# Fixed narrow target windows for the four chunks of an edge group

## The diff under test

The group's window is 21 columns, and each chunk gets 13 of them at a fixed offset (0, 1, 4 and 8). The key becomes source block times 13 plus the distance from the chunk's own first column, so `key1h` has 130 columns per chunk, and the twelve products of a group write 10 pieces of 13 columns, 21 apart, into the bank. The addition into A takes 21 columns. The distances are made by four subtractions in place of one before the loop. The general path, which the flag guards, uses windows of 13 likewise.

```diff
-    GC, WIN = 4, 22
+    GC, SW, SUB = 4, 13, (0, 1, 4, 8)
+    WIN = SUB[-1] + SW
...
-    KEYS = T * WIN
+    KEYS = T * SW
...
-            def products(ps, slot):
+            def products(to, slot):
                 for j in range(GC):
                     for part in range(3):
-                        last = mm(ps[:, 0:KEYS], src_w[:, slot, j, part, :], key1h[:, slot, j, :],
-                                  start=(j == 0 and part == 0), stop=(j == GC - 1 and part == 2))
+                        last = mm(to(j), src_w[:, slot, j, part, :], key1h[:, slot, j, :].rearrange("p (b w) -> p b w", w=SW),
+                                  start=(j == 0 and part == 0), stop=(j == GC - 1 and part == 2), skip_group_check=True)
                 return last
+
+            def sub_window(ps):
+                window = ps[:, 0:T * WIN].rearrange("p (b w) -> p b w", w=WIN)
+                return lambda j: window[:, :, SUB[j]:SUB[j] + SW]
...
-                products(bank[s % PSR], s % RING).then_inc(grp_out, 1)
+                products(sub_window(bank[s % PSR]), s % RING).then_inc(grp_out, 1)
...
-            step(v.tensor_scalar(rel[:], dst_f[:], dst_f[:, 0:1], None, ALU.subtract))
+            for j in range(GC):
+                here = slice(j * P, (j + 1) * P)
+                last = v.tensor_scalar(rel[:, here], dst_f[:, here], dst_f[:, 0:1], float(SUB[j]), ALU.subtract, ALU.subtract)
+            step(last)
...
-            step(v.scalar_tensor_tensor(out=key_f[:], in0=blk_f[:], scalar=float(WIN), in1=rel[:], op0=ALU.mult, op1=ALU.add))
+            step(v.scalar_tensor_tensor(out=key_f[:], in0=blk_f[:], scalar=float(SW), in1=rel[:], op0=ALU.mult, op1=ALU.add))
...
-                v.tensor_tensor(win, win, bank[s % PSR][0:TP, 0:KEYS].rearrange("p (b w) -> p b w", b=T), ALU.add).then_inc(A_step, 1)
+                v.tensor_tensor(win, win, bank[s % PSR][0:TP, 0:T * WIN].rearrange("p (b w) -> p b w", b=T), ALU.add).then_inc(A_step, 1)
```

More of the change, by code:

```diff
@@ L76, in gps_layer @@
     assert GPI % RING == 0 and GPI % PSR == 0 and G == FULL + 1 and 0 < TAIL and KEYS % 2 == 0
-    NWIN = -(-N // WIN)
-    AW = max(NWIN * WIN, N + WIN)
+    NWIN = -(-N // SW)
+    AW = max(NWIN * SW, N + WIN)
+    assert len(SUB) == GC and all(b <= a + SW for a, b in zip(SUB, SUB[1:])) and T * WIN <= 512
     SLOTS = 188
@@ L174, in gps_layer @@
         key1h = graph("key1h", [P, RING, GC, KEYS], BF16)
-        h_lo_at = graph.at
-        H_lo = graph("H_lo", [TP, T, D], F32R)
         first = Region(nc, shared)
@@ L217, in gps_layer @@
         xn2T = second("xn2T", [P, KD, TP])
-        assert second.at <= h_lo_at
+        h_lo_at = max(graph.at, second.at)
+        H_lo = Region(nc, h_lo_at)("H_lo", [TP, T, D], F32R)
         moe = Region(nc, keep.at)
@@ L610, in _ @@
                     pe.wait_ge(gen_step, n * GEN_STEPS + 8)
-                    products(bank[0], 0).then_inc(gen_out, 1)
+                    products(lambda j: bank[0][:, 0:KEYS].rearrange("p (b w) -> p b w", w=SW), 0).then_inc(gen_out, 1)
             PKT, PMM = bank[4], (bank[5], bank[1])
@@ L1068, in _ @@
             step(v.tensor_scalar(inside[:], rel[:], 0.0, None, ALU.is_ge))
-            step(v.scalar_tensor_tensor(out=inside[:], in0=rel[:], scalar=float(WIN), in1=inside[:], op0=ALU.is_lt, op1=ALU.mult))
+            step(v.scalar_tensor_tensor(out=inside[:], in0=rel[:], scalar=float(SW), in1=inside[:], op0=ALU.is_lt, op1=ALU.mult))
             v.tensor_reduce(n_in[:], inside[:], AX_X, ALU.add)
-            step(v.scalar_tensor_tensor(out=key_f[:], in0=blk_f[:], scalar=float(WIN), in1=rel[:], op0=ALU.mult, op1=ALU.add))
+            step(v.scalar_tensor_tensor(out=key_f[:], in0=blk_f[:], scalar=float(SW), in1=rel[:], op0=ALU.mult, op1=ALU.add))
             step(v.scalar_tensor_tensor(out=key_f[:], in0=key_f[:], scalar=1.0, in1=inside[:], op0=ALU.add, op1=ALU.mult))
@@ L1186, in _ @@
                 v.memset(A[:], 0.0)
-                v.memset(win_lo[:], -float(WIN)).then_inc(gen_w, 1)
+                v.memset(win_lo[:], -float(SW)).then_inc(gen_w, 1)
                 with dve.Fori(0, NWIN) as w:
                     dve.wait_ge(gen_w, w + 1)
-                    v.tensor_scalar(win_lo[:], win_lo[:], float(WIN), None, ALU.add).then_inc(gen_w, 1)
+                    v.tensor_scalar(win_lo[:], win_lo[:], float(SW), None, ALU.add).then_inc(gen_w, 1)
                     wait_apart(gen_w, w + 2)
@@ L1204, in _ @@
                         link(v.tensor_scalar(gen_in[:], gen_rel[:], 0.0, None, ALU.is_ge))
-                        link(v.scalar_tensor_tensor(out=gen_in[:], in0=gen_rel[:], scalar=float(WIN), in1=gen_in[:], op0=ALU.is_lt, op1=ALU.mult))
-                        link(v.scalar_tensor_tensor(out=gen_key[:], in0=bcol, scalar=float(WIN), in1=gen_rel[:], op0=ALU.mult, op1=ALU.add))
+                        link(v.scalar_tensor_tensor(out=gen_in[:], in0=gen_rel[:], scalar=float(SW), in1=gen_in[:], op0=ALU.is_lt, op1=ALU.mult))
+                        link(v.scalar_tensor_tensor(out=gen_key[:], in0=bcol, scalar=float(SW), in1=gen_rel[:], op0=ALU.mult, op1=ALU.add))
                         link(v.scalar_tensor_tensor(out=gen_key[:], in0=gen_key[:], scalar=1.0, in1=gen_in[:], op0=ALU.add, op1=ALU.mult))
@@ L1213, in _ @@
                         dve.wait_ge(gen_out, n + 2)
-                        win = A[:, :, ds(w * WIN, WIN)]
+                        win = A[:, :, ds(w * SW, SW)]
                         v.tensor_tensor(win, win, bank[0][0:TP, 0:KEYS].rearrange("p (b w) -> p b w", b=T), ALU.add).then_inc(gen_step, 1)
```

## The program it belongs to

```python
src = concatenate([s, d, loop]); dst = concatenate([d, s, loop])   # 20000 + 20000 + 1250 edges
o = argsort(dst, stable=True); src, dst = src[o], dst[o]
...
xn = layernorm(x)
h = einsum('ni,oi->no', xn, W)
out = segment_sum(h[src] * edge_weight[:, None], dst, num_segments=1250)
gnn = where(out >= 0, out, alpha * out)
x = x + gnn + linear_attention(xn)          # 8 heads, elu features
x = x + moe(layernorm(x))                   # 8 experts, top 2, capacity 187
```

## Where the time went without the edit

| | |
|---|---|
| measured time, median of 3 | 763.53 us |
| time of the profiled execution | 766.34 us |
| span of the profile | 764.6 us |
| TensorE busy | 672.3 us (88%) |
| VectorE busy | 589.8 us (77%) |
| L542, products of a group, 972 matmuls | 104.2 us busy |
| L1111, weighted source rows, 81 times | 77.3 us busy |
| L1106, one-hot rows of the key, 81 times | 49.6 us busy |

### Its profile

How to read it: one execution, slowest core, us unless ns; L and a number is a source line. 1 busy time by engine, 2 the same in 40 slices (tenths; PEclk the granted TensorE clock), 3 DMA queues, 4 the chain that set the end, 5 groups by cost and what they waited for, 6 DMA issues and landing times.

```text
span 764.6 us, 13927 instructions
## 1 busy us (share of the span) xinstructions
PE 672.3 (88%) x4497; PEld 604.0 (79%) x4497; DVE 589.8 (77%) x1118; ACT 337.5 (44%) x718; POOL 245.2 (32%) x195
## 2 busy tenths in 40 slices
PE   3999999999999999994225899999999999999993
PEld 3888888888888777773013889999999999999993
DVE  3699999999993755664876794979797988979761
ACT  2511111111124434333101665959585968777751
POOL 5300000000000000001004254585949585767661
PEclk9699999999999999997555899999999999999997
DMA  8700000000000101115105156586768677677712
GB/s 243 212 1 1 0 0 0 0 0 0 0 1 1 50 34 52 53 33 203 65 0 185 58 169 235 166 244 228 216 223 251 221 241 227 221 218 236 240 15 26
DMA packets 43933, 87.37 MB, mean 114 GB/s; under 512 B 2509, under 2 KB 2672, under 8 KB 43907
## 3 DMA queue, kind: packets, MB, share of 16 engines
q1 hardware_dynamic: 40367, 80.80, 32.5%
q0 software_dynamic: 3072, 6.13, 3.8%
q10 hardware_dynamic: 468, 0.10, 0.1%
HBM read 78.85 MB, written 8.18 MB: 114 GB/s over the span
## 4 chain that ended last, share of the span: by engine, by line
PE 54%; DVE 18%; issue 10%; DMA 7%; ACT 5%; POOL 4%; DVEq 2%; ACTq 0%; SPq 0%; POOLq 0%
PE bank L772 11%; PE bank L542 10%; PE bank L773 8%; PE bank L566 7%; DMA xg<-xn_rows,token 5%; PE bank L648 5%; DVE pre L1445 2%; PE bank L590 2%; PE bank L581 2%; ACT parts L982 2%; DVE hid L1420 2%; DVE parts L1407 2%; PE bank L518 2%; POOL parts L461 1%; POOL xg L447 1%
## 5 line engine op out<-in xcount | busy, mean ns | idle before, releaser
L982 ACT ACTIVATE parts<-raw 128x512 fp32r<-128x512 f32 x256 | 142.3, 618 | 33.2 <-PE bank L773 30.5
L772 PE MATMUL bank<-xgT,parts 128*128 128x376 f32 x512 | 151.6, 339 | 3.2 <-DVE pre L1445 1.8
L772 PE MATMUL bank<-hid,parts 128*128 128x376 f32 x512 | 151.9, 338 | 1.3 <-DVE pre L1445 1.3
L773 PE MATMUL bank<-xgT,parts 128*128 128x256 f32 x512 | 144.0, 281 | 0.0
L773 PE MATMUL bank<-hid,parts 128*128 128x256 f32 x512 | 143.8, 281 | 0.0
L1407 DVE TENSOR_TENSOR parts<-raw,parts 128x512 fp32r<-128x512 f32 x122 | 115.3, 967 | 13.4 <-ACT parts L982 13.4
L459 POOL TENSOR_TENSOR parts<-raw,parts 128x512 fp32r<-128x512 f32 x61 | 88.8, 1456 | 109.3 <-ACT parts L982 109.1
L542 PEld LDWEIGHTS bank<-key1h,src_w 128*128 128x128 bf16 x972 | 92.6, 99 | 18.4 <-issue 16.4
L542 PE MATMUL bank<-key1h,src_w 128*128 128x220 bf16 x972 | 104.2, 259 | 2.9 <-DVE A L1128 2.9
L424 POOL MEMSET lower_e<- 125x64 f32 x1 | 0.2, 156 | 326.5 <-DVE stats L1281 326.5
L772 PEld LDWEIGHTS bank<-xgT,parts 128*128 128x128 f32 x512 | 97.3, 190 | 4.1 <-DVE pre L1445 2.3
(11 more groups left out here) (246 smaller groups left out, 924.9 us busy)
## 6 DMA issues: line engine op xcount, KB each, us to landing
raw<-in_L_ffn_w_dram SPq DMA_DIRECT2D x64, 1024.0 KB, 5.2
out_dram<-X SPq DMA_DIRECT2D x10, 250.0 KB
xn_rows<-xn_t SPq DMA_DIRECT2D x10, 250.0 KB
X<-in_x_dram SPq DMA_DIRECT2D x1, 2240.0 KB
raw_qk<-in_L_mix_W_qkv_dram SPq DMA_DIRECT2D x1, 2048.0 KB, 8.4
raw_g<-in_L_gnn_W_dram SPq DMA_DIRECT2D x1, 1024.0 KB, 18.0
Wv<-in_L_mix_W_qkv_dram SPq DMA_DIRECT2D x1, 1024.0 KB, 21.0
Wo<-in_L_mix_W_out_dram SPq DMA_DIRECT2D x1, 1024.0 KB, 21.4
```

Of the source, the lines that this page charges most:

```text
L772: mm(ps[:, 0:2 * SLOTS], parts[:, slot, 0, row, cols], moving, start=start, stop=False, skip_group_check=True)
L773: return mm(ps[:, 0:WIDE], parts[:, slot, 1, row, cols], moving[:, 0:WIDE], start=False, stop=stop, skip_group_check=True)
L982: av(parts[:, c % WR, 0, j, :], raw[:, c % WR, j, :], ACT.Copy).then_inc(w_hi_ready, 1)
```

## Forecast, written ahead of the run

TensorE was taken as the narrower engine before, VectorE as the bound after: 2.05 to 2.12 us per group in place of 2.35, saving 19 to 24 us over 81 groups. Forecast 742 us, range 735 to 751.

## On the chip

Change in run time: -2.8%.

The changed kernel takes 743.8 us (median, 742.43 to 744.44); the kernel before, run beside it, 763.97 us (762.69 to 768.35). The ratio, estimated from all runs and not from the two medians, is 0.9723, 95% interval 0.9693 to 0.9753: 21.2 us less by it, between 18.9 and 23.5 (20.2 by the medians).

The account below looks back on a forecast made before the run.

Parts of the forecast that it names:

- VectorE becomes the bound: Adjacency loop: VectorE's work falls from 2.25 to about 2.05 us per group, above TensorE's 1.85; its wait should nearly go.
- the 2.05 to 2.12 that were forecast: Time of one group in the adjacency loop, in us, in place of 2.35; 81 groups save 19 to 24 us.
- 2.35 us per group: Starting time of a group in the adjacency loop before the change, from some 59.5 groups in 140 us.
- VectorE's terms: Adjacency loop: key comparison 0.19 us less per group, addition to A about 0.01 us less; other comparison and weighting stay.
- TensorE's term: Adjacency loop: 90 columns fewer save 0.04 us per product, 0.48 us per group of twelve, leaving about 1.85 us of work.
- the risk named for the slower side: Ten pieces of 13 columns may cost TensorE more; at 0.13 us per product, kernel near 786 us; slower: chance 0.06.
- The step that failed: Adjacency loop: if only TensorE's gain fails to count, the VectorE term alone gives 16 us, about 748.
- hardly 3% behind: Adjacency loop, 100 to 150 us: TensorE, the narrower engine, busy 49.35 of 50 us, VectorE 47.94.
- Reaching the end: All stages after the adjacency loop start after the last group, so the loop's saving should reach the end.
- The extra subtractions: Three more subtractions before the loop were to cost some tenths of a microsecond.

## Afterwards

### Why the prediction was mostly right, and where it was not

**Main cause.** In the loop over the 81 edge groups TensorE and VectorE were both nearly full (98.4% and 95.2% in 140 us), each with its own chain of work per group. The change shortens both chains. With TensorE's part alone (VectorE still compares 220 key columns per chunk) the kernel gained 11.8 us, and VectorE was then 99.3% busy; with VectorE's part alone (TensorE still streams 220 columns) it gained 3.1 us, and TensorE was then 99.4% busy. Together they gain 21.2 us, more than the 14.9 of the sum, because each part is cut off by the other engine. (The parts were timed beside later runs of the kernel before, at 766.61 us and not 763.97; the traces, read from inside the loop, say the same.) A group went from 2.351 to 2.046 us, 0.305 less; with the parts alone it took 2.209 and 2.314, 0.142 and 0.037 less. In each of these four kernels a group takes 0.01 to 0.04 us more than the busy time per group of the busier engine.

**The time.** 742 us was predicted, in a range of 735 to 751, and 743.8 measured. The forecast that VectorE becomes the bound is borne out: it is 98.9% busy in the changed kernel, its wait for TensorE (5.8 us in 140) no longer appears among the waits, and TensorE waits for it instead. A group takes 2.046 us, just under the lower edge of the 2.05 to 2.12 that were forecast. That is the mean over the whole loop; of it VectorE works 2.00 us and stands 0.04. Luck had a part in this: the forecast started from 2.35 us per group, read as 59.5 groups in 140 us. In that stretch 705 products passed, 58.75 groups of twelve, 2.38 us each; 2.35 is the mean over the whole loop, whose last groups, for which VectorE has nothing left to prepare, follow each other in 1.13 us.

**VectorE's terms.** The key comparison was to fall from 613 to 425 ns, from the slope of 0.52 ns per element between two comparisons of other widths; it measured 425. The addition to A was to lose about 10 ns; its median went from 382 to 372. The Trainium skill, "VectorE: DVE Perf Modes", section "The perf-mode tier table", states that a bf16 tensor_tensor on SBUF runs in the 2x mode, and one that reads PSUM in the 1x mode. The trace agrees: the bf16 comparison takes 0.52 ns per element (613 ns for 880, 425 for 520), and f32 additions that read PSUM take 1.06 (382 ns for 220 elements, 691 for 512). The longer addition, in the kernel before:

```profile
L1161 DVE TENSOR_TENSOR H_lo<-bank,H_hi 125x512 f32 x7 | 4.8, 691 | 0.0
```

**TensorE's term, mis-sized.** A narrow product was put at 0.067 us (0.107 less 0.04) and measured 0.0745, so TensorE's work per group came to 155.2/80 = 1.94 us over the loop and not 1.85. Writing ten pieces of 13 columns is most of the difference: with the same 130 columns in one contiguous run a product took 0.0692 us. The other 2 ns are the slope: 90 columns fewer saved 0.107 - 0.0692 = 0.038 us and not 0.04. Little or none of this reached the end: with one contiguous run a group took 0.013 us less, and that kernel 742.0 us against 743.8, in a single run, which is too few to tell. The mechanism of the risk named for the slower side (pieces cost TensorE more) is real, but at 5 ns per product; the 0.13 us per product that it was priced with would be some 60 ns more than one run.

**The step that failed.** The prediction said that if TensorE's gain failed to count, VectorE's term alone would give 16 us, about 748. With TensorE's products as wide as before and VectorE's work shortened the kernel took 762.3 us, 3.1 us less than before. The step priced VectorE's saving as if VectorE stood on the path by itself, though the same text had TensorE at 49.35 of 50 us; with TensorE unchanged the saving turns into waits (9.4 us in 140). The remark that VectorE was "hardly 3% behind" was the key to the other half: the narrower engine can give back only so much until the other one is full. The measure of that is VectorE's idle time, 6.7 of 140 us or 0.114 per group; with TensorE's part alone a group in that stretch went from 2.38 to 2.26 us, 0.12 less, of which some 0.01 is the addition to A, shorter there too.

**Reaching the end.** All later stages start after the last group. The last addition started 24.8 us earlier in the trace and the span ended 23.9 us earlier, so the assumption holds to within 1 us. From the last addition to the end it is 532.1 to 534.1 us in the five traces, so the missing 0.9 us lies within their spread. The extra subtractions cost 0.38 us, within the "some tenths" allowed for them.

### What to carry to other kernels

When two engines of a pipeline are both nearly full, as here at 98 and 95%, price a change by what each of them has left afterwards, and take the larger; a saving on one engine counts only down to the other's work per step. A change that narrows the data they share shortens both at once, and can be worth more than the sum of its halves. Take the busy time and the number of steps from the same stretch, and do not mix them with a mean over the whole loop: here a group took 2.38 us in the middle and 2.35 in the mean, as the last groups were short.

### What the runs showed of the hardware beyond expectation

A matmul whose 130 output columns go to PSUM in ten pieces of 13 takes 74.5 ns of TensorE's busy time, against 69.2 with one contiguous run: 5 ns, or 8%. In the timelines, where 12 more products in a row lengthen a stretch from 0.92 to 1.66 us with pieces and from 0.85 to 1.54 with one run, they follow each other in about 62 and 57 ns. The Trainium skill, "PSUM — Partial Sum Buffer", section "Specifications (TRN2)", says that any non-contiguous access pattern slows matmuls significantly. The runs agree in the direction; the size here is small. Most of it was hidden behind VectorE: with one run TensorE was busy 0.04 us less per group (151.9 in place of 155.2 us over the loop), and a group was 0.013 us shorter.
